# Key rows loaded one group ahead of the filter rows in a graph network's message pass

## What was changed

Each load counts on a semaphore of its own: the keys on `keys_in`, the filter rows on the new `rows_in`. On SyncE's queue the load of the keys of a group stands one place ahead of the load of the filter rows of the group before it. The row one-hot waits for the keys alone, the product for the filter rows.

```diff
+        pE.rows_in = [sem("rows_in0_E"), sem("rows_in1_E")]
...
-            def message_rows(local):
+            def messages_E(i, b):
+
+                sp.wait_ge(pE.taken, i * 2 + (b + 1))
+                sp.nop(nofuse=True)
+                sp.dma_start(srows[:, b, 0:GK[b], :],
+                             tab_m[bass.ds(i * SE, SE), :].rearrange("(p k) f -> p k f", k=BODY)
+                             [:, GO[b]:GO[b] + GK[b], :]).then_inc(pE.rows_in[b], 16)
+
+            def keys_E(i, b):
+
+                sp.wait_ge(pE.hotT, i * 2 + (b + 1))
+                sp.nop(nofuse=True)
+                sp.dma_start(drow_e[b][:, 0:GK[b] * P],
+                             krow_d[0:1, bass.ds(i * SE + GO[b] * P, GK[b] * P)].broadcast_to([P, GK[b] * P]))\
+                    .then_inc(pE.keys_in[b], 16)
+
+            def rows_of_E():
+
+                keys_E(0, 0)
+                with sp.Fori(0, ITERS - 1) as i:
+                    keys_E(i, 1)
+                    messages_E(i, 0)
+                    keys_E(i + 1, 0)
+                    messages_E(i, 1)
+                keys_E(ITERS - 1, 1)
+                for b in range(2):
+                    messages_E(ITERS - 1, b)
...
             def rows_E(i, b):
-                dve.wait_ge(pE.keys_in[b], (i + 1) * 32)
+                dve.wait_ge(pE.keys_in[b], (i + 1) * 16)
                 dve.wait_ge(pE.gat, i * 4 + (2 * b + 1))
...
                     hot_cols(hots_e[b], s_rel, i, b).then_inc(pE.hot, 1)
+                    dve.wait_ge(pE.rows_in[b], (i + 1) * 16)
                     for h, (k0, k1) in enumerate(E_HALVES[b]):
```

More of the change, by code:

```diff
@@ L763, in _, with messages_only @@
                 sp.wait_ge(rows_sent[b], ITERS * GK[b] * 16)
-            def message_rows(local):
+            def messages_E(i, b):
[20 more added lines that the diff above has]
+                    messages_E(ITERS - 1, b)
+            def messages_only():
                 with sp.Fori(0, ITERS) as i:
                     for b in range(2):
[L768 to L780, removed]
+                        messages_E(i, b)
+            fast(rows_of_E, messages_only)
             begin(sp, "tq_tab")
@@ L1755, in _ @@
                         dve.wait_ge(pE.gathered[b], pE.have_rows(i, b))
-                        dve.wait_ge(pE.keys_in[b], (i + 1) * 16)
+                        dve.wait_ge(pE.rows_in[b], (i + 1) * 16)
                         dve.wait_ge(pE.scat, g1)
```

## The computation

```python
h = x @ w_in + b_in
Wij = ssp(f_ij @ w_f1 + b_f1) @ w_f2 + b_f2
Wij = Wij * rcut_ij[:, None]
idx_i, idx_j = (pairlist[0], pairlist[1])
x_ij = h[idx_j] * Wij
agg = jax.ops.segment_sum(x_ij, idx_i, num_segments=n_atoms)
```

## Where the time went without the edit

| | before |
|---|---|
| median of 3 runs | 5247.58 us (5245.71 to 5248.98) |
| the profiled execution | 5246.27 us |
| its span in the trace | 5244.6 us |
| TensorE busy | 3956.3 us (75%) |
| VectorE busy | 2999.5 us (57%) |
| stretch of the pass in the trace | 3293 to 3864 us |
| VectorE busy in the pass | 342.38 us |
| TensorE busy in the pass | 378.55 us |

### Its profile

The page is one execution under the profiler, slowest core; times in us unless marked ns, Lnnn a source line. Parts: engine busy times, 40 slices in busy tenths (PEclk is TensorE's granted clock), DMA queues, the critical chain, the costliest instruction groups (busy, mean ns, idle before and its releaser), DMA issues.

```text
span 5244.6 us, 105841 instructions
## 1 busy us (share of the span) xinstructions
PE 3956.3 (75%) x34430; PEld 3000.6 (57%) x34464; DVE 2999.5 (57%) x4591; ACT 1002.2 (19%) x2359; POOL 1409.9 (27%) x1443
## 2 busy tenths in 40 slices
PE   4888883577477599996799993666665888888884
PEld 3556662455244477774566762555642577777762
DVE  6859373233333266666533332555534788888885
ACT  3667651000000011112111111000012211111111
POOL 3657565666677666600000000000000000000000
PEclk6555555555555588887677775677675899999996
DMA  2222212455111322210100001222210111111110
GB/s 52 54 56 61 54 47 50 143 182 182 53 34 37 72 80 81 76 42 13 50 0 0 0 0 27 94 89 91 91 40 31 56 60 58 58 58 59 62 40 13
DMA packets 287112, 307.45 MB, mean 59 GB/s; under 512 B 173154, under 2 KB 206692, under 8 KB 287044
## 3 DMA queue, kind: packets, MB, share of 16 engines
q1 hardware_dynamic: 256292, 253.67, 16.3%
q0 software_dynamic: 30752, 52.88, 3.3%
HBM read 239.97 MB, written 66.47 MB: 58 GB/s over the span
## 4 chain that ended last, share of the span: by engine, by line
PE 33%; issue 23%; DVE 8%; DMA 6%; ACT 2%; SPq 2%; DVEq 0%; POOL 0%; POOLq 0%; PEldq 0%; PEld 0%
PE acc L2336 7%; PE small L2303 5%; PE acc L2255 5%; DMA big<-krow_d 5%; PE acc L2289 4%; PE small L2346 3%; DVE big L1211 2%; DVE big L1259 2%; DVE big L1736 1%; PE small L2302 1%; PE acc L2426 1%; PE small L2367 1%; PE acc L2015 1%; PE acc L1984 1%; PE acc L1991 1%
## 5 line engine op out<-in xcount | busy, mean ns | idle before, releaser
L936 POOL DMA_INDIRECT tab_m<-big,idx_a x806 | 894.1, 1109 | 295.6 <-issue 237.9
L971 POOL PARTITION_ALL_REDUCE zall<-zsum x1 | 0.4, 424 | 2898.9 <-DVE zsum L1952 2898.9
L2458 PE MATMUL acc<-big 128*128 x4836 | 621.9, 276 | 0.0
L2458 PEld LDWEIGHTS acc<-big 128*128 128x128 bf16 x4836 | 457.4, 97 | 129.7 <-issue 0.4
L1205 DVE TENSOR_SCALAR big<-big,iota_p 128x1792 bf16<-128x1792 f16 (+1 forms) x403 | 261.0, 674 | 263.1 <-DMA big<-krow_d 253.0
L2336 PE MATMUL acc<-big 128*128 128x128 bf16 x2418 | 357.0, 256 | 32.2 <-issue 30.5
L2303 PE MATMUL small<-big 128*128 128x128 f32 x1612 | 354.2, 355 | 0.0
L2218 PE MATMUL acc<-big 128*128 x1612 | 260.2, 190 | 101.1 <-DVE ed L1513 41.8
L1211 DVE TENSOR_TENSOR big<-iota,s_al 128x5376 bf16<-128x5376 f16 (+1 forms) x62 | 171.0, 2759 | 278.1 <-PE acc L2336 191.3
L2255 PE MATMUL acc<-big 128*128 128x12 bf16 x1612 | 253.7, 190 | 98.0 <-issue 77.7
L2336 PEld LDWEIGHTS acc<-big 128*128 128x128 bf16 x2418 | 238.2, 101 | 156.1 <-issue 42.9
(11 more groups left out here) (314 smaller groups left out, 7490.2 us busy)
## 6 DMA issues: line engine op xcount, KB each, us to landing
big<-krow_d SPq DMA_DIRECT2D x93, 448.0 KB, 4.5
big<-krow_s SPq DMA_DIRECT2D x62, 448.0 KB
big<-krow_s SPq DMA_DIRECT2D x62, 384.0 KB
big<-krow_d SPq DMA_DIRECT2D x62, 384.0 KB, 3.8
tab_lin<-big SPq DMA_DIRECT2D x31, 448.0 KB, 2.5
big<-tab_lin POOLq DMA_DIRECT2D x31, 448.0 KB
big<-tab_m SPq DMA_DIRECT2D x31, 448.0 KB, 3.3
ed<-krow_s SPq DMA_DIRECT2D x31, 448.0 KB, 3.6
```

What stands on the lines that cost most here:

```text
L936: nc.gpsimd.indirect_dma_start(tab_m[:, :], bass.IndirectOffsetOnAxis(ap=idx_a[:, b, k:k + 1].bitcast(U32), axis=0), back[b][:, k, :], Non ...
L2458: ins = mm(o, hotT_f[b][w][:, tile], slots_kv[:, 2 * w * 6 * D + part * 2 * D:][:, bass.ds(slots[k] * (6 * D), 2 * D)], start=w == 0 and p ...
```

## Measured

New time over old: 0.970, so faster.

| | before | after |
|---|---|---|
| median of 4 runs | 5246.84 us (5245.71 to 5248.98) | 5090.18 us (5088.25 to 5091.11) |
| span in the trace | 5244.6 us | 5088.9 us |
| first to last product of the pass | 3292.9 to 3862.9 us, 570.0 us | 3289.5 to 3705.9 us, 416.4 us |

The ratio is 0.970, with a 95% interval of 0.9688 to 0.9711: 156.7 us less. In the two traces the spans differ by 155.7 us. Of these 153.6 us lie between the first and the last product of the pass (570.0 - 416.4) and 3.4 us ahead of it (3292.9 - 3289.5); behind it 1.3 us come back (1381.7 us from the last product to the end, then 1383.0).

The account below looks back on a forecast made before the run. The pass was to be bounded between VectorE's 410 us and TensorE's 434 us, taken as 421 us, 150 us less. With the other stages unchanged, 5247.6 - 150 = 5098 us, range 5072 to 5130.

Parts of the forecast that it names:

- The wait vanishes and no wait for a load takes its place: In the pass, VectorE's 161.5 us of waits for the key load go, and no wait of the queue replaces them.
- What bounds the pass then: Without the key wait, VectorE's or TensorE's own time limits the pass, to between 410 and 434 us.
- 410 us: In the pass, VectorE without its key wait: 571.0 - 161.5 = 409.5 us, 55.9 us of gather waits included.
- 434 us: In the pass, TensorE's 378.55 us of matmuls plus 55.4 us before them, if all its VectorE waits go.
- 421 us: The time taken for the whole pass, between the VectorE and TensorE limits; 150 us less than before.
- the gain of the clock: In the pass, a denser TensorE may be granted more than 0.72 and shrink its own share; no size given.
- The sum: Whole kernel: the pass loses 150 us, stages before and behind keep their times; 5247.6 - 150 = 5098 us.
- The way to a slower kernel: In the pass, filter rows come late for the product, 4.2 us open per group; near 5347 us, slower 0.02.

## Review

### Why the prediction was right

**The main cause.** The keys of each group used to be issued behind the filter rows of the same group. These waited until the products had freed their buffer, although the keys' own buffer had long been free: in the trace of before the keys issued at 3521.55 us went into a buffer whose one-hot had ended at 3508.06 us, 13.5 us earlier (about one and a half groups of 9.2 us; the prediction said almost two). So in every group VectorE waited for the key load, 161.5 us in 60 waits over the pass. The change takes this wait off the pass, which fell from 570.0 to 416.4 us. Three runs show what of the change does it, beside a kernel before of 5243.81 us. With the semaphores parted and the old queue order the kernel took 5247.34 us, no change clear of noise; with the new order and a one-hot that still waited for both loads, 5181.81 us; with both parts, and the keys only just ahead of the filter rows of their own group, the pass took 415.6 us, as with the change itself. Order and semaphore are needed together; the further place of lead is not.

The Trainium skill, in "DMA: Bandwidth & Descriptors", section "Anatomy of one DMA — SWDGE (gpsimd) path", says that a wait on a semaphore happens on the sequencer that issues the transfer, ahead of its dispatch. This case's trace agrees, on SyncE's queue: the keys left 0.58 us behind the filter rows that waited (3520.97, 3521.55), and with the order turned their wait was gone.

**The wait vanishes and no wait for a load takes its place.** Right. The load of the keys now goes out 12.0 us ahead of its one-hot in place of 4.2. None of the queue's loads holds VectorE from the first product on. The two waits for keys that are left, 6.4 us, belong to the first two groups and stand ahead of it. The filter rows, now waited for by the product alone, never show as a wait.

**What bounds the pass then.** The prediction set two floors, 410 us by VectorE without its wait for the keys and 434 us by TensorE at the clock of before, with the pass at 421 us between them. It came out at 416.4 us. TensorE is the bound: its matmuls are 71% of the chain of waits in the pass, and where it no longer reads slot numbers for the scatter, the pass falls by a further 18.6 us, to 397.8 us, and TensorE waits 120.5 us for VectorE (92.5 ahead of the gather, 28.0 ahead of the scatter). The pass lies below 434 us because TensorE's share shrank, as the prediction allowed for: busy 339.69 us in place of 378.55 us with as many matmuls, at a granted clock of 0.90 in place of 0.72, a mean over its two levels of 1.2 and 2.4 GHz. Its idle time ahead of the gather without a releaser did not stay at 55.4 us but grew to 61.6, and 18.0 us of its waits for VectorE were left (13.5 + 4.5).

Two things here were luck or missed. The 421 us were a value between the floors and no sum; the prediction gave the gain of the clock no size, and by its TensorE floor alone the pass would have ended at 434 us. And the 410 us were no floor: they held 55.9 us in which VectorE waits for the gather, and the kernel with constant slots went below them, to 397.8 us, with 50.5 us of these waits and VectorE busy 338.24 us in place of 342.38.

The Trainium skill, in "TensorE: Matmul & The Clock Gate", section "Part 1: The HAM clock gate (the "warmup" mystery)", says that the throttled clock is the default and activity releases it. The rise from 0.72 to 0.90 as TensorE's waits for VectorE ahead of the gather fell from 138.6 to 18.0 us fits that. But neither the waits nor the busy share give the mean clock by themselves: with the new order and a one-hot that waited for both loads TensorE waited 73.6 us for the product and was busy 365.04 us of 499 (73%) at 0.80, and with constant slots it waited 92.5 us for it and was busy 280.00 us of 400 (70%) at 0.90. How much of the saving is the clock's own was not tried by itself.

**The sum.** 150 us were forecast and 156.7 us measured; the two traces differ by 155.7 us. The pass was taken to fall by 150 us and fell by 153.6, since the gain of the clock had been left open. The stages ahead were taken to keep their time and were 3.4 us shorter, and the stages behind gave back 1.3 us. The 3.4 us can't be put down to the change with any safety: in the three kernels that issue the keys of a group ahead of its filter rows and wait for the keys alone, the first product came at 3289.5, 3290.8 and 3298.9 us. In the trace of the change the first one-hot came 3.6 us earlier (3288.46, 3284.89) and the zeroing matmuls ahead of the pass 1.9 us earlier (3282.28, 3280.41); the 1.7 us between the two fit the first load of the keys, which now goes out ahead of the filter rows.

**The way to a slower kernel.** The prediction's way to a loss was that the filter rows, queued behind a load that waits for a later one-hot, would come late for the product. They did not: the load of one group's filter rows goes out right behind the product that frees their buffer (3503.11, after a product from 3502.30 to 3502.72), as before.

### What to carry to other kernels

On this queue, which issues in order, the keys were as late as the wait of the filter rows ahead of them; look for a load that lands late although its own buffer was free long before, and put it ahead of the load that has to wait. Then see that its reader does not wait for the slower load through a shared count, for the one without the other brought nothing or less than half here. The gain ends where the next engine binds, so add up that engine's busy and idle time in the stage first, and keep in mind that its clock may change when it is fed better (0.72 to 0.90 here).

### What was not expected of the hardware

With constant slot numbers for the scatter, whose sums then land in the wrong slots, TensorE gained more than the gap ahead of the gather. Not only the 61.6 us of idle time went; TensorE was also busy 280.00 us in place of 339.69 us, with as many matmuls at the same mean granted clock of 0.90. In the timelines 42 weight loads of the scatter took 1.41 us with constants and 1.94 us with numbers that were read, both at a granted clock of 1.00 over just these stretches:

```profile
3507.21 1.41 PEld L2407 LDWEIGHTS acc<-big 128*128 128x128 bf16 x42
```

```profile
3502.07 1.94 PEld L2407 LDWEIGHTS acc<-big 128*128 128x128 bf16 x42
```

The first line is of the kernel with constants, the second of the kernel after. The rest of the pass bears them out. Of the 60 stretches of 42 loads that the timelines show with constants, 48 took 1.39 to 1.41 us, seven 1.49 to 1.82 and five, all at a granted clock of 0.50, 2.26 to 2.32; the 59 with numbers that were read took 1.87 to 2.54 us. So the clock does not explain the difference. Whether the register in the address or the place in the sums makes it was not tried.
